# Moving the skip projection to the message stage, a new order of the first stage, four load buffers in routing

### What is the reference?

```python
xn = layernorm(x)
identity = xn @ W_skip + b_skip                  # the skip projection
h = (xn @ W_gat).reshape(N, 8, 64)
a_src = einsum('nhc,hc->nh', h, att_src); a_dst = einsum('nhc,hc->nh', h, att_dst)
e = leaky_relu(a_src[src] + a_dst[dst])          # edges and one loop per node
alpha = segment_softmax(e, dst)
out = segment_sum(alpha * h[src], dst) + gat_bias
x = x + gelu(batchnorm(out)) + identity
h2 = layernorm(x)
w_full = top-2 of softmax(h2 @ Wgate)            # routing to 4 experts
gate = silu(h2 @ Wg)                             # computed in the routing stage
core = sum over experts of w_full * gated_delta_rule(q, k, v, beta, g)
x = x + (rmsnorm(core) * o_norm_weight * gate) @ Wo
```

### What does the change do?

The skip weights, bias, PSUM tiles and stores leave project_nodes. It stores the transposed normed tile to DRAM instead. Its order is new: TensorE transposes a tile ahead of the projection, VectorE takes moments two tiles ahead and norms tile t+2 between the products and the score sums of tile t. send_messages loads the transposed tiles (three buffers), projects them by W_skip (52 tiles ahead of a small matmul that the softmax needs, 28 behind it), adds the bias by a matmul with one row of ones, copies on ScalarE and stores; the fill of the table agg is issued by ScalarE instead of SyncE, and 55 instead of 56 source rows are held. route has four load buffers instead of two. Small semaphores are merged into counted ones, and one semaphore for weights serves all stages.

```diff
@@ project_nodes @@
                 def store_turned(t, b):
+                    sp.wait_ge(*ST.after(t, "xT"))
+                    sp.dma_start(d["xT"][bass.ds(t, 1)]..., xT[:, b]...).then_inc(*xT_out.done(b))
                 def store(t, b):
                     for part in PARTS:
-                        sp.dma_start(tile_rows(d["skip"], t, part), skip[part, b]).then_inc(*out.done(b))
                         sp.dma_start(tile_rows(d["source"], t, part), row[part, b]).then_inc(*out.done(b))
                         sp.dma_start(tile_rows(d["att"], t, part), row[part, b, 0:ROW_A]).then_inc(*out.done(b))
-                    for b in range(2):
-                        load(i * 2 + 2 + b, b)
-                        store(i * 2 + b, b)
+                    for b in range(2):
+                        load(i * 2 + 3 + b, 1 - b)
+                        store_turned(i * 2 + 1 + b, 1 - b)
+                        store(i * 2 + b, b)
@@ VectorE
-                    norm(i * 2 + 1, i, 1, dve)
-                    scores(i * 2, i, 0, dve)
-                    norm(i * 2 + 2, i + 1, 0, dve)
-                    scores(i * 2 + 1, i, 1, dve)
+                    for b in range(2):
+                        t = i * 2 + b
+                        moments(t + 2, i + 1, b, dve)      # bn_stats, bn_aggr
+                        products(t, b, dve)                # waits for the row copy of t
+                        normed(t + 2, b, dve)              # xn
+                        scores(t, i, b, dve)               # the two reductions
@@ TensorE
-                        (transposes of t; wait for their copy; matmuls of p_h; matmuls of p_s)
+                transposes(0, 0)
+                with pe.Fori(0, NT // 2 - 1) as i:
+                    for b in range(2):
+                        transposes(i * 2 + 1 + b, 1 - b)
+                        project(i * 2 + b, b)
@@ ScalarE
+                        turned(i * 2 + 1 + b, i + b, 1 - b)
+                        rows(i * 2 + b, i, b)
@@ send_messages @@
-    HELD = 56
+    HELD = 55
+    NX, FIRST = 3, 52
+                def load(t):
+                    if t >= NX:
+                        sp.wait_ge(*TK.after(t - NX, "skip"))
+                    sp.dma_start(xT[:, t % NX], d["xT"][t]).then_inc(*xT_in.done(t % NX))
+                def store(t):
+                    sp.wait_ge(*SK.after(t, "skip"))
+                    for part in PARTS:
+                        sp.dma_start(tile_rows(d["skip"], t, part), skip[part, t % 2]).then_inc(*skip_out.done(t % 2))
@@ TensorE
+                def skip_rows(t):
+                    pe.wait_ge(*xT_in.after(t // NX, t % NX))
+                    pe.wait_ge(*SK.after(t - 2, "skip"))
+                    nc.tensor.matmul(p_k[t % 2][0:TP], k["ones"][0:1, 0:TP], bskip[:], start=True, stop=False)
+                    for c in range(KC):
+                        last = nc.tensor.matmul(p_k[t % 2][0:TP], xT[:, t % NX, c * TP:(c + 1) * TP], w[:, c], start=False, stop=c == KC - 1)
+                    last.then_inc(*TK.done("skip"))
+                for t in range(FIRST):
+                    skip_rows(t)
                 pe.wait_ge(maxima) ; 16 small matmuls of p_b
+                for t in range(FIRST, NT):
+                    skip_rows(t)
@@ ScalarE
+                    (the fill of agg, two DMAs, issued here)
+                for t in range(FIRST):
+                    skipped(t)                             # copy of p_k to skip
                 (two exponentials of the softmax)
+                for t in range(FIRST, NT):
+                    skipped(t)
@@ route @@
-        xT = m.sb("xT", [P, 2, 2, KC * TP])
+        xT = m.sb("xT", [P, 4, 2, KC * TP])
-        TG = m.steps("tensor_gate", "gate", 4)
+        TG = m.steps("tensor_gate", "gate", 8)
-                    sp.wait_ge(*TG.after(t - 3, "gate"))
+                    sp.wait_ge(*TG.after(t - 7, "gate"))
-                for b in range(2):
+                for b in range(4):
                     load(2 * b, b)
```

More of the change, by code:

```diff
@@ L215, in project_nodes @@
         p_h = [m.ps(f"p_h{b}") for b in range(2)]
-        p_s = [m.ps(f"p_s{b}") for b in range(2)]
-        weights = m.sem("weights")
+        weights = k["weights"]
         x_in = m.moves("x_in", 2)
-        out = m.moves("out", 6)
+        out = m.moves("out", 4)
+        xT_out = m.moves("xT_out")
         LN = m.steps("norm", "stats aggr xn")
-        V = m.steps("vector", "skip psrc pdst asrc adst")
+        V = m.steps("vector", "psrc pdst asrc adst")
         G = m.steps("gpsimd", "veps rstd")
-        S = m.steps("scalar", "xT h")
-        T = m.steps("tensor", "xT h skip")
+        S = m.steps("scalar", "h")
+        ST = m.steps("scalar_turned", "xT")
+        T = m.steps("tensor", "h")
+        TT = m.steps("tensor_turned", "xT")
         passed_sp = k["passed_sp"]
@@ L267, in norm, with normed, products @@
                 nc.vector.bn_aggr(mv[:, b], stats[:, b]).then_inc(*LN.done("aggr"))
+            def normed(t, b, dve):
                 dve.wait_ge(*G.after(t, "rstd"))
-                dve.wait_ge(*T.after(t - 2, "xT"))
+                dve.wait_ge(*TT.after(t - 2, "xT"))
                 nc.vector.tensor_scalar(xn[:, b], x[:, b], mv[:, b, 0:1], rstd[:, b], ALU.subtract, ALU.mult).then_inc(*LN.done("xn"))
[L272 to L275, removed]
+            def products(t, b, dve):
                 dve.wait_ge(*S.after(t, "h"))
@@ L279, in scores @@
                 nc.vector.tensor_tensor(prod[:, 1], row[:, b, ROW_H:ROW_W], att[0:TP, 1], ALU.mult).then_inc(*V.done("pdst"))
+            def scores(t, i, b, dve):
                 dve.wait_ge(*V.after(t, "psrc"))
+                dve.wait_ge(*out.after(i, b, 1))
                 nc.vector.tensor_reduce(row[:, b, 0:H], heads(prod[:, 0]), AX.X, ALU.add).then_inc(*V.done("asrc"))
@@ new lines, in transposes, with project @@
+                def transposes(t, b):
+                    pe.wait_ge(*LN.after(t, "xn"))
+                    pe.wait_ge(*ST.after(t - 2, "xT"))
+                    for c in range(KC):
+                        last = nc.tensor.transpose(p_t[b][:, c * TP:(c + 1) * TP], xn[:, b, c * P:(c + 1) * P], k["ident"][0:TP, 0:TP])
+                    last.then_inc(*TT.done("xT"))
+                def project(t, b):
+                    pe.wait_ge(*ST.after(t, "xT"))
+                    pe.wait_ge(*S.after(t - 2, "h"))
+                    for c in range(KC):
+                        last = nc.tensor.matmul(p_h[b][0:TP, :], xT[:, b, c], w[:, c], start=c == 0, stop=c == KC - 1)
+                    last.then_inc(*T.done("h"))
@@ L322, in _ @@
+                give_credit(pe, T, TT)
+                pe.wait_ge(weights, 48)
+                transposes(0, 0)
+                with pe.Fori(0, NT // 2 - 1) as i:
+                    for b in range(2):
+                        transposes(i * 2 + 1 + b, 1 - b)
+                        project(i * 2 + b, b)
+                transposes(NT - 1, 1)
+                for b in range(2):
+                    project(NT - 2 + b, b)
             @block.scalar
             def _(act):
-                give_credit(act, S)
@@ L325, in _, with turned @@
-                for i in turns(act, NT // 2):
-                    for b in range(2):
[L327 to L334, removed]
+                def turned(t, i, b):
+                    act.wait_ge(*TT.after(t, "xT"))
+                    act.wait_ge(*T.after(t - 2, "h"))
+                    act.wait_ge(*xT_out.after(i, b, 1))
+                    nc.scalar.copy(xT[:, b].rearrange("p c t -> p (c t)"), p_t[b][:, 0:KC * TP]).then_inc(*ST.done("xT"))
@@ new lines, in rows @@
+                def rows(t, i, b):
+                    act.wait_ge(*T.after(t, "h"))
+                    act.wait_ge(*out.after(i, b, 1))
+                    act.wait_ge(*V.after(t - 2, "pdst"))
+                    nc.scalar.copy(row[:, b, ROW_H:ROW_W], p_h[b][0:TP, :]).then_inc(*S.done("h"))
+                give_credit(act, S, ST)
+                turned(0, 0, 0)
+                for i in turns(act, NT // 2 - 1):
+                    for b in range(2):
+                        turned(i * 2 + 1 + b, i + b, 1 - b)
+                        rows(i * 2 + b, i, b)
@@ L336, in root @@
+                turned(NT - 1, NT // 2 - 1, 1)
+                for b in range(2):
+                    rows(NT - 2 + b, NT // 2 - 1, b)
             def root(t, b, pool):
@@ L346, in _ @@
                 give_credit(pool, G)
[L347 to L351, removed]
+                with pool.Fori(0, NT // 2) as i:
+                    for b in range(2):
+                        root(i * 2 + b, b, pool)
 def order_edges(nc, k, a, d):
@@ L557, in send_messages @@
         rows = m.sb("rows", [TP, NR, AG_W])
-        fix = m.sb("fix", [TP, AG_W])
-        blank = m.sb("blank", [TP, AG_W])
+        fix, blank = x[:, 0], rows[:, 0]
+        w = m.sb("w", [P, KC, DIM])
+        bskip = m.sb("bskip", [1, DIM])
+        xT = m.sb("xT", [P, NX, KC * TP])
```

(46 more changed lines are left out.)

200 lines of the change are left out of this document (98 added, 102 removed).

### What does the profiler show before the change?

How to read it: one execution, slowest core, us unless ns; L and a number is a source line. 1 busy time by engine, 2 the same in 40 slices (tenths; PEclk the granted TensorE clock), 3 DMA queues, 4 the chain that set the end, 5 groups by cost and what they waited for, 6 DMA issues and landing times. The chain is left out here.

```text
span 6823.0 us, 145400 instructions
## 1 busy us (share of the span) xinstructions
PE 5367.3 (79%) x46453; PEld 3557.9 (52%) x46453; DVE 3779.8 (55%) x8115; ACT 2482.3 (36%) x5794; POOL 2084.4 (31%) x1912
## 2 busy tenths in 40 slices
PE   6689910045799999468799999989998999999787
PEld 5344400011344444223577777777777777777433
DVE  5355511644566666400465656666666566656688
ACT  1111100011344444101554555555555555555322
POOL 4100055732466666353111111111111111111344
PEclk6899965589899999789888889899898999989899
DMA  1233353567555555586343434444444444444687
GB/s 31 85 93 93 94 150 89 141 184 207 158 159 165 161 164 158 78 79 112 99 111 106 116 105 114 109 111 123 112 115 111 120 111 111 121 109 114 184 237 221
DMA packets 971988, 863.53 MB, mean 127 GB/s; under 512 B 676270, under 2 KB 697523, under 8 KB 971266
## 3 DMA queue, kind: packets, MB, share of 16 engines
q1 hardware_dynamic: 826047, 573.73, 32.5%
q0 software_dynamic: 133024, 261.57, 14.3%
q10 hardware_dynamic: 12320, 20.49, 0.8%
HBM read 497.65 MB, written 357.01 MB: 125 GB/s over the span
## 5 line engine op out<-in xcount | busy, mean ns | idle before, releaser
L1269 PE MATMUL tokens_p_w<-tokens_w,tokens_xT 128*125 128x512 f32 x1920 | 859.3, 597 | 0.0
L1684 POOL DMA_INDIRECT delta_xv<-values,delta_idx_l x162 | 158.3, 977 | 2001.1 <-DVE delta_s L1731 2000.5
L1269 PEld LDWEIGHTS tokens_p_w<-tokens_w,tokens_xT 128*125 128x125 f32 x1920 | 348.9, 188 | 388.7 <-issue 388.5
L1761 DVE TENSOR_TENSOR delta_bm<-delta_e,delta_dec 128x512 f32<-128x512 f32 x338 | 216.0, 680 | 491.6 <-PE delta_e L1920 483.2
L1822 ACT ACTIVATE delta_dec<-delta_e,delta_xe 128x128 f32<-128x128 f32 x1352 | 385.7, 368 | 275.3 <-PE delta_e L1915 275.2
L1719 DVE TENSOR_TENSOR delta_lane_x<-delta_lane_x,delta_lane_p 128x30 f32<-128x30 f32 (+2 forms) x1230 | 409.0, 333 | 42.9
L1914 PE MATMUL delta_e<-delta_gb,all_before 128*128 128x512 f32 x676 | 426.7, 718 | 0.2 <-ACT delta_gb L1808 0.2
L1715 DVE TENSOR_TENSOR delta_lane_p<-delta_lane_a,delta_lane_x 128x30 f32<-128x30 f32 (+2 forms) x1230 | 405.0, 329 | 34.8
L1808 ACT ACTIVATE delta_gb<-all_at_or_after,delta_xe 128x128 f32<-128x128 f32 x1360 | 415.9, 392 | 13.0 <-DMA delta_xe<-keys,delta_idx_e 13.0
L1401 PE MATMUL route_p_g<-route_w,route_xT 128*125 128x512 f32 x640 | 318.0, 660 | 99.8 <-DMA route_xT<-xT 99.1
L1998 PE MATMUL delta_c<-delta_r,delta_U 128*128 128x64 f32 x2560 | 358.6, 299 | 33.4 <-DVE delta_r L1730 33.4
(11 more groups left out here) (357 smaller groups left out, 11639.5 us busy)
## 6 DMA issues: line engine op xcount, KB each, us to landing
o<-delta_o SPq DMA_DIRECT2D x160, 256.0 KB, 2.3
values<-tokens_row SPq DMA_DIRECT2D x80, 448.0 KB
within<-delta_bm SPq DMA_DIRECT2D x672, 32.0 KB, 1.7
delta_lane_a<-within SPq DMA_DIRECT2D x42, 512.0 KB
inv<-delta_lane_x SPq DMA_DIRECT2D x41, 512.0 KB, 2.7
invT<-delta_lane_t SPq DMA_DIRECT2D x41, 512.0 KB, 4.0
delta_U<-invT SPq DMA_DIRECT2D x648, 32.0 KB
xT<-tokens_xT SPq DMA_DIRECT2D x80, 250.0 KB, 2.7
```

The lines of the kernel that those rows point to most:

```text
L1269: last = nc.tensor.matmul(p_w[j][b][0:TP, :], xT[:, b, c], w[:, j, c], start=c == 0, stop=c == KC - 1)
```

### How fast was the old version?

| | us |
|---|---|
| median of 3 runs | 6847.93 |
| profiled execution, its own time | 6824.76 |
| its span in the trace | 6823.0 |
| TensorE matmul busy | 5367.3 (79%) |
| VectorE busy | 3779.8 (55%) |
| ScalarE busy | 2482.3 (36%) |
| GpSimd busy | 2084.4 (31%) |

### What did the forecast say?

The prediction took TensorE to pace the first stage before, and a ring of 7.4 us a tile after the change. Its sum was 6848 - 38 (first stage) + 20 (message stage) - 30 (routing) = 6800 us, range 6710 to 6900.

### Did it help?

Change in run time: -1.1%.

On one chip the kernel before took 6840.84 us (median of 5 runs, 6822.65 to 6852.0) and the changed one 6772.36 us (median of 5, 6729.43 to 6785.89). The ratio is 0.9894 with a 95% interval of 0.9856 to 0.9931: about 1.06% faster. The profiled execution took 6764.34 us, its span is 6762.6 us.

The account below looks back on a forecast made before the run.

Parts of the forecast that it names:

- the first stage gave 87 us more than forecast: First stage: 78 us gained by the shorter tile, less 40 us for the clock, so 38 us returned.
- The ring in the first stage: First stage: projection, row copy, products, norm and transposes wait in a loop, 7.4 us a tile, 0.98 us less than before.
- 0.3 us of handovers: First stage: estimated waits between engines round the loop, added to 7.10 us to give 7.4 us a tile.
- the charge of 0.5 us a tile: First stage: lower TensorE clock behind a new pause of about 3.1 us in every tile, 40 us lost.
- The forecast of the slower outcome: First stage: clock drops in every pause, stage 166 us longer, kernel about 7000 us; slower given 0.17.
- Forecast 20 us more: Message stage: 41 MB of added traffic makes later gathers and scatters cost 20 us more.
- the work on the idle TensorE: Message stage: skip work of 80 tiles, about 4.4 us each, some 350 us on an idle TensorE beside 500.
- Forecast for the two further load buffers: Routing: four load buffers hide part of the wait for xT while scatters slow the queues, 30 us back.

### Why the prediction had the direction and the range, and which terms it missed

The prediction was 6800 us in a range of 6710 to 6900; the measured median is 6772.36 us. Against the medians it is a forecast of 48 us gained and a result of 68 us. The mechanisms were mostly right, but that the sum came so close is luck: in the traces the first stage gave 87 us more than forecast, and 23 us more in the message stage, 46 us in the delta stage and some small differences took most of that back.

**The main cause.** The skip projection left the first stage. That stage fell from 667.5 to 542.2 us, 125 us, and it is the largest gain in the trace. With the skip projection out and the old order of the stage kept, it took 489.6 us. So the new order did not make the gain, it took 53 us from it. The second gain is routing with four load buffers instead of two. The totals weigh the two otherwise than the traces: with two buffers put back, the changed kernel ran at 0.9999 (0.9972 to 1.0025) of the time before, against 0.9894 with four. So moving the projection brought nothing that the whole kernel's time shows, and the measured 1.06% is about what the buffers add. Of the first stage's gain 43 us went into the message stage; where the rest went is only in part known (see the delta stage).

**The ring in the first stage.** The prediction said that the new order closes a ring, a loop of steps that each wait for the one before: projection on TensorE, its copy to a row on ScalarE, two products and the norm of a later tile on VectorE, and that tile's transposes on TensorE, 7.4 us a tile. The mechanism was right: with VectorE's norm moved ahead of the products, two lines swapped, the stage fell from 542.2 to 436.6 us. The size was 0.6 us a tile too long: 6.81 us measured. It had 0.1 us too much before the row copy, 0.68 us for each of three VectorE passes where starts follow each other at 0.60, 0.1 us too much for the transposes, and 0.3 us of handovers where the one after the row copy took some 0.15. That is some 47 us over 80 tiles, the largest error in size.

**The clock in the first stage.** The step that failed in kind was the charge of 0.5 us a tile, 40 us, for a lower clock behind TensorE's new pause in every tile. The pause came as foreseen, 2.73 us instead of the 3.1 forecast, and the granted clock stayed at 0.96 to 1.00 in the windows from 400 to 700 us; a projection took 3.60 us as a rule. The charge had been set between a pause of 2.77 us without loss and one of 5.76 us with a loss in routing before the change. But the length of a pause does not decide alone. In routing before the change 32 matmuls ran at full speed behind a pause of 3.45 us, and in the changed first stage one projection took 6.20 us behind the same 2.72 us as its neighbours. The first row is from the kernel before, the others are from the changed one:

```profile
2876.89 13.99 PE L1401 MATMUL route_p_g<-route_w,route_xT 128*125 128x512 f32 x32 [3.45 <-DMA route_xT<-xT]
```

```profile
489.16 1.09 PE L321 MATMUL nodes_p_t<-all_ident,nodes_xn 125*128 125x125 f32 x4 [2.72 <-DVE nodes_xn L282]
490.04 6.20 PE L328 MATMUL nodes_p_h<-nodes_w,nodes_xT 128*125 128x512 f32 x8
```

With the skip projection out and the old order of the first stage, projections behind pauses of no more than 1.20 and 0.91 us took 5.39 us at times, instead of 3.70, and the clock was 0.91 from 400 to 500 us. The Trainium skill, page "TensorE: Matmul & The Clock Gate", section "HAM oscillation — how this bites in real kernels", says that a wait of TensorE that is long enough closes the gate again, so that each tile starts slow. The changed first stage, with a pause of 2.73 us in each tile, did not do that; the routing row with 5.76 us was followed by slow matmuls. The forecast of the slower outcome, a drop in each pause and about 7000 us, hung on the same step.

**The message stage.** This stage took over the skip projection. Forecast 20 us more, measured 42.7 us. Without any skip work it took 529.5 us as before, and with the skip matmuls alone, on data in SBUF, 528.9 us. So the work on the idle TensorE was free, as said. The traffic was undercharged: gathers 17 us longer, messages and scatters 15 us. These two are put down to the traffic because nothing else was left; the traffic was not tried by itself. Another 16 us were not foreseen: ScalarE was held for 65.49 us by the issue of the fill of agg, the table that the messages are added into, TensorE waited 45.08 us for it, and the 52 skip tiles ahead of the small matmuls that the softmax needs were not done in time. With the fill in 27 pieces this wait went and the stage took 556.8 us. The start of the stage gave 4 us back.

**Routing.** Forecast for the two further load buffers 30 us back, measured 28.4 us in the two traces. With two buffers put back in the changed kernel the stage took 425.0 us against 385.0. Over all profiles the means are 366.0 us with four buffers (seven) and 418.9 us with two (three), so 53 us is the better figure, and 30 was low. The wait for xT went from 99.1 to 3.7 us. Only a part of it came back as time, because TensorE then waited for the copies out of PSUM, and these for stores of the gate: 275.1 us against 117.6.

**The delta stage.** It was not in the sum, as none of its code changed. It took 3141.3 us before and 3187.1 us after, with the same instructions. Ten profiles gave 3090.3 to 3187.1 us for it, and two profiles of one kernel differed by 57 us. The time goes roughly with the granted clock, 0.90 at the shortest and 0.88 at the longest. Whether the change shifts this stage is open, but the record leans to it: five profiles with skip traffic in the message stage gave 3153 to 3187 us (mean 3164) and five without 3090 to 3147 us (mean 3128), with no overlap. The totals lean the same way: without the skip traffic the three ratios were 0.9758, 0.9766 and 0.9769 against 0.9894 of the changed kernel, some 86 us, of which the message stage explains 44. So moving the projection may cost more than the message stage shows. TensorE's work there is not the reason, since the matmuls alone left it at 3141.2 us. In the two traces its 46 us, with 5 us of small differences, are what separates the 111 us of the changed stages from the 60 us of the spans.

### What carries over to other kernels?

Before moving work a tile ahead, follow one tile round all engines in the new program order, and add up the steps between two uses of the bounding engine: as in the first stage here, an engine that serves tile t+1 first hands its wait to tile t. Price the removal and the reorder apart. A DMA of many rows can hold the engine that issues it (65.49 us here for two of them), so it should not be issued by an engine that another one waits for, or it should be cut into pieces. Check what a stage gains against the time of the whole kernel: here 120 us of one stage left no trace in the total without the routing buffers.

### What did the runs show of the hardware?

- The issue of two DMAs that fill 81 node tiles of agg took 65.49 us on ScalarE's queue, and its first copy came only behind them. The Trainium skill, page "Perfetto Trace Analysis", section "DMA Instruction — HWDGE (DVE, Sync)", says that the sequencer is free for its next instruction only once all descriptors have been generated, and that the data moves after that or beside it. The trace agrees on the hold: the copy came right behind the 65.49 us, and with the fill in 27 pieces between the copies the first copy came 50 us earlier.
- In routing, while the scatters of single numbers ran (2740.6 to about 3071 us), the four-buffer kernel moved 99 GB/s at a DMA share of 1.06. The two-buffer kernel before moved 86 GB/s at 0.88 in the matching stretch. The share counts the time of packets, so it can pass 1. With more loads in flight the same stretch moved more bytes, and the stores then took the wait.
- The delta stage of unchanged code varied by 97 us over ten profiles, with mean granted clocks of 0.88 to 0.90, and by 57 us over two profiles of one kernel. The 97 us are more than the whole measured effect of this change, so a difference of two profiles has to be read by stages.
